# Rotary queries laid into both partition halves by GpSimd copies in place of DMAs

**Profiler page.** The page is one execution under the profiler, slowest core; times in us unless marked ns, Lnnn a source line. Parts: engine busy times, 40 slices in busy tenths (PEclk is TensorE's granted clock), DMA queues, the critical chain, the costliest instruction groups (busy, mean ns, idle before and its releaser), DMA issues.

```text
span 3389.5 us, 41934 instructions; the slowest of 8 cores (3306.2 to 3389.5 us)
## 1 busy us (share of the span) xinstructions
PE 2899.7 (86%) x15746; PEld 1359.3 (40%) x15746; DVE 1124.0 (33%) x1679; ACT 1198.0 (35%) x1336; POOL 167.8 (5%) x302
## 2 busy tenths in 40 slices
PE   1787788787775886759999989999999999999999
PEld 0343444344332332324444434444444444444444
DVE  2555565565544432333434433222210000000010
ACT  0334555565544321235555556655500000000000
POOL 0001110101000000000000000011110000000110
PEclk9889999898888898879999999999999999999999
DMA  9987889888989789989998999898742222222332
GB/s 205 260 200 141 158 160 168 157 171 156 172 164 178 175 219 233 236 251 286 289 288 286 287 260 296 274 289 276 241 129 77 75 75 80 75 75 76 129 132 92
DMA packets 523845, 634.92 MB, mean 187 GB/s; under 512 B 416880, under 2 KB 416880, under 8 KB 499840
## 3 DMA queue, kind: packets, MB, share of 16 engines
q1 hardware_dynamic: 504512, 570.04, 64.5%
q0 software_dynamic: 19136, 62.21, 7.9%
HBM read 440.01 MB, written 102.76 MB: 160 GB/s over the span
## 4 chain that ended last, share of the span: by engine, by line
PE 40%; DMA 9%; issue 3%; ACT 2%; DVE 1%; SPq 1%; DVEq 0%; POOL 0%; ACTq 0%; POOLq 0%
PE ps L1209 22%; PE ps L1231 18%; DMA stg<-w_p 8%; ACT Bs L1112 2%; DVE gpart L1149 1%; DMA gb<-w_p 1%; DMA gsum<-stat 0%; SPq L1029 0%; DMA trep<-gsum 0%; DVE wq L1131 0%; SPq L1042 0%; POOL y L1085 0%; ACT wq L1108 0%; DVEq L1171 0%; ACT L1108 0%
## 5 line engine op out<-in xcount | busy, mean ns | idle before, releaser
L1209 PE MATMUL ps<-BB,wq 128*128 128x512 bf16 x5632 | 1232.1, 381 | 57.6 <-DVE wq L1131 57.4
L1209 PEld LDWEIGHTS ps<-BB,wq 128*128 128x128 bf16 x5632 | 550.9, 98 | 738.2 <-issue 89.2
L1231 PE MATMUL ps<-wq,h_sb 128*128 128x512 bf16 x2816 | 608.1, 379 | 0.0
L1231 PEld LDWEIGHTS ps<-wq,h_sb 128*128 128x128 bf16 x2816 | 275.5, 98 | 332.2
L1108 ACT ACTIVATE wq<-stg,tcol 128x2048 bf16<-128x2048 f32 x132 | 264.5, 2004 | 386.9 <-DMA stg<-w_p 253.4
L1131 DVE TENSOR_TENSOR wq<-wq,Bs 128x2048 bf16<-128x2048 bf16 x132 | 161.8, 1226 | 629.5 <-ACT Bs L1112 629.5
L666 ACT ACTIVATE gb<-gb 128x1024 f32<-128x1024 f32 x178 | 189.6, 1066 | 335.6 <-DMA gb<-w_p 333.5
L651 PE MATMUL ps<-wo,ot 128*128 128x512 bf16 x1024 | 244.6, 404 | 67.5 <-DMA ot<-BB 66.6
L1097 ACT ACTIVATE dump<-ps 128x1024 f32<-128x1024 f32 x88 | 89.3, 1015 | 592.8 <-PE ps L1209 592.8
L1125 DVE TENSOR_TENSOR h_sb<-dump,ps 128x1024 bf16<-128x1024 f32 x88 | 107.1, 1217 | 557.7 <-PE ps L1209 557.7
L1112 ACT ACTIVATE Bs<-stg,tcol 128x2048 bf16<-128x2048 f32 x132 | 262.5, 1989 | 0.0
(11 more groups left out here) (83 smaller groups left out, 2000.5 us busy)
## 6 DMA issues: line engine op xcount, KB each, us to landing
gb<-w_p SPq DMA_DIRECT2D x264, 512.0 KB, 6.1
stg<-w_p SPq DMA_DIRECT2D x132, 1024.0 KB, 9.8
w1qT<-wq SPq DMA_DIRECT2D x44, 512.0 KB, 10.6
w2qT<-wq SPq DMA_DIRECT2D x44, 512.0 KB, 10.3
w3qT<-wq SPq DMA_DIRECT2D x44, 512.0 KB, 8.1
wq<-w1qT SPq DMA_DIRECT2D x44, 512.0 KB, 3.7
wq<-w2qT SPq DMA_DIRECT2D x44, 512.0 KB, 3.6
wq<-w3qT SPq DMA_DIRECT2D x44, 512.0 KB, 3.6
```

Of the source, the lines that this page charges most:

```text
L1209: ins = e.matmul(px(m, c)[:, hf * 512:(hf + 1) * 512] .rearrange("p (a b) -> p a b", b=128), w[:, kc * 128:(kc + 1) * 128], BT[:, t0 // 12 ...
L1231: ins = e.matmul(pu(tl), h_sb[:, c * FT + tl * 128: c * FT + (tl + 1) * 128], w[:, ci * 512:(ci + 1) * 512], start=(c == 0), stop=(c == HC ...
```

**Starting point.**

| | before |
|---|---|
| time, median of 3 runs (range), us | 3383.26 (3376.89 to 3393.58) |
| profiled execution, us | 3391.06 |
| its span, slowest core (all cores), us | 3389.5 (3306.2 to 3389.5) |
| TensorE matmul busy, us | 2899.7 (86%) |
| VectorE busy, us | 1124.0 (33%) |
| ScalarE busy, us | 1198.0 (35%) |
| GpSimd busy, us | 167.8 (5%) |
| busy share of the DMA engines, 480 to 700 / 700 to 900 / 900 to 1100 us | 0.86 / 0.88 / 0.93 |
| granted TensorE clock in the same stretches | 0.91 / 0.92 / 0.84 |

**Reference program.**

```python
q = rmsnorm(x @ w_dq, g_q) @ w_uq                  # 16 heads of 128 + 64
q_nope, q_rope = (q[..., :Dn], rope(q[..., Dn:]))
k_rope = rope(x @ w_ukrope)                        # one for all heads
scores = einsum('bhqd,bhkd->bhqk', q_nope, k_nope)
scores = scores + einsum('bhqd,bkd->bhqk', q_rope, k_rope)
attn = softmax(where(causal, scores * scale, -inf))
x = x + (attn @ v) @ w_o
x = x + (sigmoid(n @ q(w1).T) * (n @ q(w2).T)) @ q(w3).T   # n = layernorm(x)
                                                           # q: ternary by mean(abs(w))
```

**Change tried.** The four DMAs of a head become four GpSimd copies, one after the other, each waiting for the one before. The next head's copies are moved ahead of the second rotary join of a head, except at the last head of a group of four, whose two joins come first. A join waits for the copies in front of it, and one semaphore, counted by copies, takes the place of two.

```diff
-    s_qr = [sem(f"qr{i}") for i in range(2)]
+    s_qr = sem("qr")
...
             def rope(key):
                 g, m = key[1], key[2]
                 c = slice(m * 256, (m + 1) * 256)
+                ropes[0] += 1
+                if ropes[1]:
+                    e.wait_ge(s_qr, ropes[1])
                 e.wait_ge(s_ed, SD[key])
...
+            ropes = [0, 0]
+
             def qassemble(h):
                 g, hl = divmod(h, 4)
                 r = slice(32 * hl, 32 * hl + 32)
-                e.wait_ge(s_rp, 8 * (g + 1))
+                ropes[1] = 4 * h + 4
+                e.wait_ge(s_rp, ropes[0])
                 if h >= 2:
                     e.wait_ge(s_sC, 8 * (h - 1))
-                e.dma_start(qr[h % 2][0:32, :], epr[g % 2][r, :]
-                            ).then_inc(s_qr[h % 2], 16)
-                e.dma_start(qr[h % 2][32:64, :], opr[g % 2][r, :]
-                            ).then_inc(s_qr[h % 2], 16)
-                e.dma_start(qr[h % 2][64:96, :], epr[g % 2][r, :]
-                            ).then_inc(s_qr[h % 2], 16)
-                e.dma_start(qr[h % 2][96:128, :], opr[g % 2][r, :]
-                            ).then_inc(s_qr[h % 2], 16)
+                for n, (d, src) in enumerate(((0, epr), (32, opr),
+                                              (64, epr), (96, opr))):
+                    e.wait_ge(s_qr, 4 * h + n)
+                    e.tensor_copy(qr[h % 2][d:d + 32, :], src[g % 2][r, :]
+                                  ).then_inc(s_qr, 1)
...
                 if h < 12:
                     if h % 4 == 0 and h >= 4:
-                        e.wait_ge(s_qr[1], 64 * (h // 2))
+                        e.wait_ge(s_qr, 4 * h)
                     rope(_b_slot(h, 0))
+                    if h % 4 != 3:
+                        qassemble(h + 1)
                     rope(_b_slot(h, 2))
+                    if h % 4 == 3:
+                        qassemble(h + 1)
...
-                if h + 1 < H:
+                if h >= 12 and h + 1 < H:
                     qassemble(h + 1)
...
-                    e.wait_ge(s_qr[h % 2], 64 * (h // 2 + 1))
+                    e.wait_ge(s_qr, 4 * (h + 1))
```

More of the change, by code:

```diff
@@ L461, in _ @@
                 elif h == 14:
-                    e.wait_ge(s_qr[1], 64 * 6)
+                    e.wait_ge(s_qr, 48)
                     woload(4)
                     woload(5)
-                if h + 1 < H:
+                if h >= 12 and h + 1 < H:
                     qassemble(h + 1)
@@ L470, in _ @@
                 woload(k)
-            e.wait_ge(s_qr[1], 64 * 8)
+            e.wait_ge(s_qr, 64)
             woload(14)
```

**After the run.**

| | before | after |
|---|---|---|
| time, median of 4 runs (range), us | 3380.07 (3366.49 to 3393.58) | 3330.11 (3320.08 to 3337.95) |
| profiled execution, us | 3391.06 | 3326.12 |
| its span, slowest core (all cores), us | 3389.5 (3306.2 to 3389.5) | 3324.6 (3280.9 to 3324.6) |
| first to last issue of a transpose of P, mean of 8 cores, us | 855.9 | 803.3 |

What follows compares the result with a forecast made beforehand. In attention no single engine was taken as full, with transfers, busy 88% of most of the stage, the nearest limit. 3383 - 18 (transfers removed) + 5 (head 0 copies) gave about 3370 us, 8 in 10 between 3342 and 3393.

Steps and rivals of the forecast that it cites:

- the price of the removed transfers: Attention stage: removing 64 software-queue transfers of 128 KB was to get back 18 us, at most 36 us.
- I credit half: Attention stage: half of the 36 us ceiling, 18 us, gained, as transposes are issued two steps ahead of use.
- The ceiling of 36 us: Attention stage: most that transposes and weight-chunk loads can get back, 8.4/62.21 of the software queue's 268 us.
- Forecast at 2.5 us each and hidden: GpSimd, each head: a copy perhaps 2.5 us, at most 5.8; four cost 10 to 23 us, hidden except for head 0.
- The extra 5 us forecast for head 0: Head 0, start of attention: four serial copies instead of landings of 5.4 to 7.2 us add about 5 us.

**Why the gain was larger than forecast.**

The forecast was 3370 us (3342 to 3393), 13 us less than before; the kernel took 3330.11, a gain of 50. The direction was right, and so was the place, the wait for the transposes of the probabilities; the price of the removed transfers was far too low.

- **Main cause.** Before, in heads 0 to 11 GpSimd issued the four transfers of the next head in the same microsecond in which the sync queue issued the transpose of the probabilities of step 3. That transpose then landed after 8.96 us instead of 5.63, and TensorE, which needs it in step 5, stood: the interval from step 4 to 5 was 10.45 us and is now 6.39. With the transfers kept and only moved ahead of the second rotary join, the time was that of before (ratio 1.0016) and the delay sat at step 1. With two transfers in place of four, the transpose landed after 7.24 us and the ratio was 0.9945 (0.9893 to 0.9997). With the copies at the old place it was 0.9828. Whether the transfers delay the transpose by their packets alone or also at its issue stays open.
- **The step that failed: "I credit half".** The forecast held that the four transfers disturb one or two of eight steps and that transposes are issued two steps ahead of use, so that half of the delay would fall into slack. There was no slack at that step. In the two heads shown, one of each kernel, TensorE wanted the transpose 4.7 to 4.8 us after its issue (landing after 9.6 us less 4.8 us of waiting before, 5.2 less 0.5 after), while even undisturbed it lands after 5.6 us on the mean: TensorE still waits for it in 85 of 96 cases (12 heads on 8 cores). Nor was step 3 a single bad spot: when the transfers were moved beside the transpose of step 1, which TensorE had hardly ever waited for, a landing 4.7 us later cost 3.69 us of waiting. And the meeting was not left to chance: the joins that release the transfers and the exponentials that release the transpose belong to the same step, so the two met in every one of heads 0 to 11.
- **The ceiling of 36 us was no ceiling.** It took the removed share of the software queue's bytes as a share of that queue's engine time. As an engine time this was not far off: the packets of a head took about 2.8 us of each engine, some 45 us for 16 heads, and over the whole kernel the queue's time fell by 32 us (from 7.9% of 3389.5 us to 7.1% of 3324.6 us). But attention gained 52.6 us, and a head of the first twelve 4.01 us, more than its 2.8 us of packets: what counted was how late the transpose landed, not the time of the packets. The DMA: Bandwidth & Descriptors page of the Trainium skill says in its section "Queues, rings and completion order" that each engine takes turns between queues packet by packet. No run here shows the turns themselves; in size the trace is near, since the transpose landed 3.3 us later beside 2.8 us of the others' packets, and 1.6 us later beside 1.1 us.
- **The copies.** Forecast at 2.5 us each and hidden, they take 1.89 us and are hidden but for 0.75 us a head in the intervals after steps 1 and 2: with nothing assembled from the third head on these were that much shorter, though attention took 801.7 us against 803.3. The extra 5 us forecast for head 0 were 3.0 in TensorE's wait for the queries, and attention began 2.3 us later.
- **Not separated.** From 280 to 1060 us the mean granted TensorE clock of the eight cores rose from 0.92 to 0.95, and the engine idled less. No run took the clock apart from the wait; its part is inside the 52.6 us. A gain by it doesn't show outside the disturbed step: the intervals after steps 0, 5 and 6 were 5.90, 5.50 and 5.71 us before and 5.88, 5.58 and 5.79 after. The busy share of the DMA engines hardly moved, as these rows of the slowest core of before and of after show (us, busy time of PE, PEld, DVE, ACT and POOL with counts, then granted clock, DMA share and GB/s):

```profile
280.00:1060.00 780.00, 609.04 (x4975) 327.28 (x4973) 454.69 (x806) 427.12 (x644) 74.01 (x128) 0.92 0.89 165
```

```profile
280.00:1060.00 780.00, 615.34 (x5154) 332.86 (x5154) 485.71 (x839) 442.54 (x666) 163.30 (x138) 0.94 0.88 166
```

A share of 0.88 to 0.89 in both says that the engines were near full either way; it doesn't say which transfer the stage was waiting for. The same traffic of weights and transposes now passes in less time.

**What to carry to other kernels.**

When a transfer is to be moved or dropped, look up what else is in flight in that microsecond and who needs it next, before pricing it by bytes: four small transfers a head, 1.3% of all bytes (8.4 of 634.92 MB), cost 1.5% of the time, because in 12 of 16 heads they met a transpose that TensorE was already short of; moved beside another transpose, they cost as much. Here two engines released by the same step met at every turn, so nearly the full delay counted, not an average over steps. A GpSimd that is idle between joins can lay out rows between partitions at 1.89 us for 32x2048 without touching the DMA engines.

**What had not been expected of the hardware.**

VectorE's small minimum of two columns, 0.16 us in every step before, took up to 1.79 us in the kernel after. Core 0, VectorE and then GpSimd (start us, duration us):

```profile
668.64 0.95 DVE L887 TENSOR_REDUCE stat<-ps 128x1 f32<-128x768 f32 x1
669.66 1.39 DVE L890 TENSOR_TENSOR stat<-stat 128x1 f32<-128x1 f32 x1
```

```profile
667.14 1.88 POOL L433 COPY qr<-epr 32x2048 bf16<-32x2048 bf16 x1 [0.25 <-POOL opr L417]
669.15 1.89 POOL L433 COPY qr<-opr 32x2048 bf16<-32x2048 bf16 x1
```

The minimum ends at 671.05 us (669.66 + 1.39), and the second copy at 671.04 (669.15 + 1.89): it was held until the copy was done. The reduction before it, which reads one input from PSUM, took the same 0.95 us beside the copies as in the kernel before. The SBUF — State Buffer page of the Trainium skill, section "SBUF: two separate sides", says that a VectorE operation with two SBUF inputs and a GpSimd operation that reads SBUF exclude each other for the whole instruction; the trace agrees. On core 0, 15 of 128 minima took over 0.4 us, 16.9 us in all, on the way from the maxima to the exponentials; without copies from the third head on the longest took 0.162 us on that run's slowest core. No difference in the kernel's time could be shown for it.
